# Two-layer transformer kernel: other unit slots in the second attention, compact keys and values, Sinkhorn scalings taken into the logarithms between turns

## Chip, cores and metric

The kernel runs on one core of a Trainium2 chip. The metric is the device time of one execution in microseconds. Engines are named as in the profile: PE (TensorE), DVE (VectorE), ACT (ScalarE), POOL (GpSimd) and SP (SyncE, which here only issues DMAs).

## What is computed

896 tokens (8 batches b of 112) of width 256, fp32, go through two layers: attention over a context of 375 keys, and an expert layer in which each token uses 2 of 8 experts. Layer 0 routes by 20 Sinkhorn iterations, layer 1 by a softmax. The reference, cut:

```python
def _sinkhorn(cost, n_iters=20, epsilon=0.05):
    la = cost / epsilon
    for _ in range(n_iters):
        la = la - logsumexp(la, axis=-1, keepdims=True)
        la = la - logsumexp(la, axis=-2, keepdims=True)
    return jnp.exp(la)

def _L0_ffn_ref(x, gate_W, W_gate, W_up, W_down):      # xf: tokens x 256
    pi = _sinkhorn(-(xf @ gate_W.T)); _, top_idx = top_k(pi, 2)
    y = silu(g) * u @ W_down                           # of every expert; F = 1024
    for k in range(2):
        out = out + y[top_idx[:, k], n_ar] * pi[:, k:k + 1]

def _L1_xattn_ref(q, k, v, ...):                       # 16 heads of 16
    scores = einsum('bhqd,bhkd->bhqk', qh, kh) * scale
    out = einsum('bhqk,bhkd->bhqd', softmax(scores), vh)
    return concat @ Wo + bo

x = x + _L0_xattn_ref(_layernorm(x), ctx, ctx, ...)    # one head of 256
x = x + _L0_ffn_ref(_layernorm(x), ...)
x = x + _L1_xattn_ref(_layernorm(x), ctx, ctx, ...)
x = x + _L1_ffn_ref(_layernorm(x), w1, w2, router_w)   # F = 512
```

## The kernel before

Each engine has one program, written in the order in which it runs; semaphores (`S("name")`) order the engines among each other. The stages, by the trace of before: first attention and the splitting of the first expert weights into two fp16 parts (0 to 72 us), the first router together with the key and value projections of the second attention (72 to 151), four expert phases over 21 tiles of 128 gathered rows (162 to 354), second attention (361 to 516), second router (516 to 527), two expert phases and the final gather (530 to 650).

**Router 0 and pieces.** The logits `la` are exponentiated to `pi`, and a turn (`sink_turn`, L1309) finds row scalings `rr` and column scalings `cc` by products alone: six VectorE steps, with a column sum by TensorE (`colsum`, L695) before the last. After each of 3 segments of 6 turns the scalings are taken in: ScalarE takes their logarithms (each change between Ln and Exp is a table load), VectorE adds them to `la`, ScalarE makes `pi` anew, and only then does the next turn begin (L1326 to L1331). Between the column sums TensorE does `piece(n)` (L660), four to a batch of the context: two products for keys (L668), one and a half for values (L674: parts with two and with one product), and with the last part the correction of the keys' low fp16 part (L681). ScalarE takes each piece out of PSUM into `khi`, `klo` and `vst`; `kv_out(b)` stores them to HBM for the second attention, keys in four strips (high part twice, ones once for all batches from `kones`, low part) and values widened to 32 columns a head with a column of ones. Before the buffers of a batch are used again, its stores have to have landed. Three pieces run AHEAD of the turns, one behind each column sum, 23 to 27 behind the last one ahead of the rank product (L708 to L717), 28 to 31 after it.

**From the mask to the experts.** VectorE makes the mask of the two chosen experts, TensorE counts and ranks (L708, L712, L715, L717), VectorE makes from it the tiles' expert numbers `te` and the hot vectors (L1380), TensorE the inverse (L729), GpSimd gathers the tiles' rows (L521), TensorE turns them (L743) and multiplies with the weights (L774). TensorE loads each tile's expert number into a register (`reg_load`, TENSOR_LOAD in the profile): READ_FIRST = 4 before the inverse, READ_THEN = 8 behind it, the other 9 in `turn_x`. The weights come in chunks by `chunk_in` through the two halves of `stage`; those of the next phase begin behind the last `kv_out`.

**Second attention.** It runs in rounds b; in round b TensorE makes, by pairs of heads, the scores of batch b + 1 (L895), from which VectorE takes row maxima (L1526), and the transposed and shifted scores of batch b (L906), which ScalarE exponentiates (L1142); after each four heads come products with the values (L921). Three PSUM banks hold scores. The rest of a batch's work is cut into units, whose places are a table: `UNITS` gives for a head h the unit and for which batch, relative to the round, it is done. TensorE does it behind the pair of h, VectorE or ScalarE at head h + 1. The units: xnT1 and xnT2 (transposes of normalised rows), q (L849), place0/1 (q into strips, L857), shift0/1 (maxima into q, L864), avT (L868), cat (L872), wo (output projection, L877), logits (L881). Each unit uses one of two PSUM banks in turn. `normal` and `spread` are VectorE's steps of the layer norms, `root1` and `q_parts` GpSimd's steps for them and for q.

## Time and profile before

| | us |
|---|---|
| median of 3 runs | 649.63 (649.54 to 649.86) |
| the profiled execution | 651.96 |
| its span in the trace | 650.2 |
| PE, DVE, ACT, POOL busy | 542.6, 423.2, 316.0, 125.8 |
| mean granted clock of TensorE | 0.845 |

A row of a timeline or of the chain begins with its start and its duration in us; times in the table of stretches are busy times. The granted clock is given as a share of 2.4 GHz: 0.50 is the 1.2 GHz level. DMA is the mean busy share of 16 DMA engines. "issue" in the chain is time in which an engine waited for nothing that the profile shows. Busy time of TensorE includes the modelled ends of its pipelined products, so that starts of neighbouring rows tell its pace.

### The profile page before, as it was taken

How to read it: one execution, taken by the hardware profiler on the slowest of the kernel's cores; microseconds unless marked ns; L12 is line 12 of the kernel's file. 1: busy time of each engine (PE TensorE's matmuls, PEld its weight loads, DVE VectorE, ACT ScalarE, POOL GpSimd, SP SyncE). 2: the span in 40 equal slices, each digit the busy share in tenths (PEclk: the TensorE clock that was granted, in tenths of full speed). 3: DMA queues.
4: the chain of work that ended last, by engine and by line, in shares of the span. 5: the costliest groups of instructions: out<-in, count | busy, mean ns of one | idle time of the engine just before them, and what ended most of it. 6: DMA issues, size and time to landing. Idle time of an engine off the chain costs nothing.

```text
span 650.2 us, 13170 instructions
## 1 busy us (share of the span) xinstructions
PE 542.6 (83%) x3993; PEld 369.5 (57%) x3993; DVE 423.2 (65%) x1168; ACT 316.0 (49%) x751; POOL 125.8 (19%) x155
## 2 busy tenths in 40 slices
PE   6987688771999999999997499999988449999990
PEld 5865444441666566666664267767766236666650
DVE  3688555550677688788786477788882346774554
ACT  1456454450788555464554035555564017873320
POOL 4111200004700000000466100111100047102440
PEclk9989655575899999999999558999995559999995
DMA  8645543457554344445463932333331226521116
GB/s 233 203 165 168 210 154 131 161 180 247 161 164 139 110 142 150 142 121 172 139 204 122 222 129 66 110 106 104 97 120 29 88 72 195 129 91 35 57 66 186
DMA packets 35933, 89.77 MB, mean 138 GB/s; under 512 B 4584, under 2 KB 23472, under 8 KB 35840
## 3 DMA queue, kind: packets, MB, share of 16 engines
q1 hardware_dynamic: 31840, 77.94, 38.5%
q0 software_dynamic: 4032, 11.02, 5.8%
q8 instruction: 38, 0.62, 0.4%
q14 instruction: 23, 0.19, 0.1%
HBM read 68.10 MB, written 22.38 MB: 139 GB/s over the span
## 4 chain that ended last, share of the span: by engine, by line
PE 65%; DVE 18%; issue 6%; DMA 6%; ACT 3%; POOL 1%; SPq 1%; POOLq 0%; DVEq 0%; ACTq 0%
PE bank L774 25%; PE bank L797 11%; DVE region L1526 6%; PE bank L785 4%; PE bank L921 2%; PE bank L674 2%; DMA region<-normal_rows,gi 2%; PE bank L849 2%; PE bank L743 2%; PE bank L895 1%; DMA keys<-region 1%; PE bank L877 1%; PE bank L906 1%; PE bank L697 1%; PE bank L598 1%
## 5 line engine op out<-in xcount | busy, mean ns | idle before, releaser
L774 PE MATMUL bank<-whi,region 128*128 x504 | 172.8, 385 | 0.0
L1229 DVE SCALAR_TENSOR_TENSOR wlo<-stage,whi 128x768 f16<-128x768 f32 x96 | 91.3, 958 | 17.0 <-ACT whi L969 16.5
L1090 ACT ACTIVATE sg<-bank 128x256 f32<-128x256 f32 x126 | 48.4, 384 | 104.3 <-PE bank L774 103.8
L774 PE MATMUL bank<-wlo,region 128*128 x252 | 97.1, 385 | 0.0
L1422 DVE SCALAR_TENSOR_TENSOR hh<-bank,sg 128x256 f32<-128x256 f32 x126 | 53.2, 423 | 59.8 <-ACT sg L1090 52.6
L528 POOL DMA_INDIRECT token_results<-region,si x42 | 47.9, 1140 | 209.3 <-DVE region L1436 208.4
L969 ACT ACTIVATE whi<-stage 128x768 f16<-128x768 f32 x96 | 80.5, 847 | 0.1
L1142 ACT ACTIVATE region<-bank 125x336 f32<-125x336 f32 x128 | 54.9, 454 | 47.2 <-PE bank L906 45.6
L774 PEld LDWEIGHTS bank<-whi,region 128*128 128x128 f16 x504 | 50.0, 99 | 48.5 <-issue 3.1
L1526 DVE TENSOR_REDUCE region<-bank 112x1 f32<-112x375 f32 x128 | 65.1, 538 | 9.8 <-PE bank L895 9.1
L797 PE MATMUL bank<-whi,hThi 128*128 x252 | 68.8, 273 | 1.0 <-DVE hTlo L1428 0.8
L797 PE MATMUL bank<-whi,hTlo 128*128 x252 | 68.7, 273 | 0.0
L797 PE MATMUL bank<-wlo,hThi 128*128 x252 | 68.7, 273 | 0.0
L521 POOL DMA_INDIRECT region<-normal_rows,gi x42 | 42.2, 1006 | 103.1 <-DVE gi L1386 91.0
L1428 DVE TENSOR_TENSOR hTlo<-bank,hThi 128x256 f16<-128x256 f32 x126 | 52.3, 415 | 2.3 <-ACT hThi L1097 2.3
L785 PE MATMUL bank<-ident,hh 128*128 128x128 f32 x252 | 48.4, 274 | 1.1 <-DVE hh L1422 0.9
L1097 ACT CAST hThi<-bank 128x256 f16<-128x256 f32 x126 | 47.1, 374 | 3.9 <-PE bank L785 3.9
L895 PE MATMUL bank<-wlo,region 64*112 64x375 f16 x128 | 40.9, 390 | 6.6 <-DVE region L1526 6.6
L785 PEld LDWEIGHTS bank<-ident,hh 128*128 128x128 f32 x252 | 34.0, 141 | 19.0 <-DVE hh L1422 2.8
L906 PE MATMUL bank<-region,wlo 64*125 64x112 f16 x384 | 42.3, 246 | 1.0 <-ACT region L1142 1.0
L1436 DVE SCALAR_TENSOR_TENSOR region<-bank,region 128x256 f32<-128x256 f32 x84 | 34.9, 416 | 2.4 <-PE bank L797 2.3
L774 PEld LDWEIGHTS bank<-wlo,region 128*128 128x128 f16 x252 | 25.0, 99 | 17.2 <-issue 0.8
(234 smaller groups left out, 863.2 us busy)
## 6 DMA issues: line engine op xcount, KB each, us to landing
stage<-in_wst SPq DMA_DIRECT2D x48, 768.0 KB, 4.2
values<-region SPq DMA_DIRECT2D x8, 750.0 KB
wlo<-keys SPq DMA_DIRECT2D x8, 750.0 KB, 11.3
region<-values SPq DMA_DIRECT2D x8, 750.0 KB
keys<-region SPq DMA_DIRECT2D x24, 187.5 KB
whi<-token_results SPq DMA_DIRECT2D x16, 224.0 KB, 5.5
normal_rows<-xn SPq DMA_DIRECT2D x2, 896.0 KB, 6.3
normal_rows<-xn SPq DMA_DIRECT2D x8, 224.0 KB, 3.1
```

The lines of the kernel that those rows point to most:

```text
L528: pool.indirect_dma_start(out=y_dram, out_offset=bass.IndirectOffsetOnAxis(ap=si[:, s:s + 1], axis=0), in_=yacc[:, s, :], in_offset=None). ...
L774: last = pe.matmul(pb[par][:, :], st[:, s, k, :], mvg[:, w, ds(off + k * 2 * FC, 2 * FC)], start=(n == 0), stop=(n == 3 * KD - 1))
L785: last = pe.transpose(pb[2 + par][:, k * 128:(k + 1) * 128], hh[:, par, k * 128:(k + 1) * 128], ident[:])
L797: last = pe.matmul(pb[4 + par][:, 0:D], st[:, par, k, :], mvg[:, w, ds(off + KD * 2 * FC + k * D, D)], start=(n == 0), stop=(n == 3 * (FC ...
L906: last = pe.matmul(pb[3 + n % 2][0:KC, j * T:(j + 1) * T], kpk[r:r + 64, b % 3, g, j * KC:(j + 1) * KC], qpk[r:r + 64, b % 3, g, :], start ...
L969: nc.scalar.mul(whi[:, c[0], ds(c[1] * EW + half * (EW // 2), EW // 2)], stage[:, v, half * (EW // 2):(half + 1) * (EW // 2)], WSCALE).the ...
L1090: nc.scalar.activation(sg[:, par, :], pb[par][:, 0:FC], ACT.Silu, scale=1.0 / WSCALE).then_inc(S("silu_ready"), 1)
L1142: nc.scalar.activation(eT[:, n % (2 * HP), :], pb[3 + n % 2][0:KC, 0:NKC * T], ACT.Exp, scale=DK ** -0.5).then_inc(S("e_ready"), 1)
L1229: nc.vector.scalar_tensor_tensor(wlo[:, w, at], stage[:, v, half * (EW // 2):(half + 1) * (EW // 2)], WSCALE, whi[:, w, at], ALU.mult, ALU ...
L1422: nc.vector.scalar_tensor_tensor(hh[:, par, :], pb[par][:, FC:2 * FC], 1.0 / WSCALE, sg[:, par, :], ALU.mult, ALU.mult).then_inc(S("h_read ...
L1428: nc.vector.tensor_tensor(hTlo[:, par, :, :].rearrange("p k n -> p (k n)"), pb[2 + par][:, 0:FC], hThi[:, par, :, :].rearrange("p k n -> p ...
L1526: nc.vector.tensor_reduce(amax[:, half, g, at:at + 1], pb[n % 3][0:T, 0:KEYS], AX.X, ALU.max).then_inc(S("max_ready"), 1)
```

## The change

Three parts:

- In router 0 a segment's last scalings go to `taken_r` and `taken_c`, and the next turn runs on the old `pi` with `taken_c`. During its column sum VectorE adds the logarithms to `la`; ScalarE then writes the new `pi` or `pi2`, which are used in turns, from the segment's second turn on; `back_c` takes `taken_c` out of the column scalings there. The loop is written out. Behind two of the column sums (`BARE`) TensorE does no piece.
- The order of pieces and register loads: 3 loads before the inverse in layer 0 and none right behind it, the others ahead of the tiles' transposes; pieces 25 and 26 behind the rank, 27 to 31 behind the inverse. ScalarE waits for the stores only at tile 6 (`khi`, `klo` and `vst` lie behind the first six tiles). Two weight chunks are issued between the stores.
- Keys go to HBM once for each of their two parts, values without ones and zeros. The ones come straight from the input to SBUF. GpSimd copies each batch's values to their wide places (`widen`). The table of units changes.

```diff
-READ_FIRST, READ_THEN = 4, 8
+READ_FIRST, READ_THEN = (3, 4), (0, 8)
+BEFORE_RANK, BEFORE_INVERSE = 25, 27
+SHARED_FROM = 6
+BARE = tuple(2 + SINK_TURNS * (j + 1) for j in range(SINK_SEGS - 1))
-UNITS = {0: ("xnT2", -2), 2: ("shift1", 0), 3: ("logits", -2), 4: ("avT", -1), 5: ("xnT1", 2), 7: ("cat", -1),
-         8: ("q", 2), 9: ("wo", -1), 10: ("shift0", 1), 12: ("place0", 2), 14: ("place1", 2)}
+UNITS = {0: (("xnT2", -2),), 2: (("shift1", 0),), 3: (("logits", -2),), 6: (("avT", -1), ("xnT1", 2)), 8: (("cat", -1),),
+         10: (("wo", -1), ("q", 2)), 12: (("shift0", 1), ("place0", 2)), 14: (("place1", 2),)}
...
+                if b in (1, 2):
+                    chunk_in(E + b - 1, b - 1, E + b - 2)
...
+            def widen(b):
+                pool.wait_ge(S("v_in"), 16 * (b + 1))
+                if b >= 2:
+                    pool.wait_ge(S("av_ps"), (b - 1) * QUADS)
+                pool.tensor_copy(vpk[:, b % 2, :, :].rearrange("p j (h w) -> p (j h) w", w=2 * DK)[:, :, 0:DK],
+                                 vraw.rearrange("p (n w) -> p n w", w=DK)).then_inc(S("v_sb"), 1)
...
+                    done = AHEAD
                     for n in range(SINK_ITERS):
                         colsum(n + 1)
-                        piece(n + AHEAD)
-                    for n in range(SINK_ITERS + AHEAD, 4 * B - 4):
+                        if n not in BARE:
+                            piece(done)
+                            done += 1
+                    for n in range(done, BEFORE_RANK):
                         piece(n)
...
+                    def take_in(j):
+                        dve.wait_ge(a_out, j * 3 + 7)
+                        ch(nc.vector.tensor_tensor(la[:], la[:], over_e(log_r), ALU.add))
+                        nc.vector.tensor_tensor(la[:], la[:], over_b(log_c[:]), ALU.add).then_inc(a_in, 1)
...
+                            if last:
+                                nc.vector.reciprocal(taken_c[:], pb[0][0:T, 0:E]).then_inc(a_in, 1)
+                                dve.wait_ge(a_in, j * 2 + 6)
+                            else:
+                                ch(nc.vector.reciprocal(cc[:], pb[0][0:T, 0:E]))
+                            if j and k == 1:
+                                ch(nc.vector.tensor_tensor(cc[:], cc[:], back_c[:], ALU.mult))
+                                dve.wait_ge(a_out, (j - 1) * 3 + 8)
+                                scaled = pi2 if scaled is pi else pi
...
-                    if h == 15 and 0 <= b - 1 < B:
+                    if h == 14 and 0 <= b - 1 < B:
                         normal(b - 1, 1)
```

TensorE's order from the rank product to the first transposes, before: `ctT,wk` are key products, `wv,ctT` value products, `region,nid` corrections.

```order
L715 MATMUL bank<-msk,ones 112x8
L717 MATMUL bank<-mh,lower 112x64
L668 MATMUL bank<-ctT,wk 128x375 x2
L674 MATMUL bank<-wv,ctT 125x256 x3
L681 MATMUL bank<-region,nid 128x375 x2
L725 TENSOR_LOAD te x4
L729 MATMUL bank<-region 128x21 x16
L733 TENSOR_LOAD te x8
L743 MATMUL bank<-ident,region 128x128 x4
```

And after, the same stretch of TensorE:

```order
L743 MATMUL bank<-msk,ones 112x8
L745 MATMUL bank<-mh,lower 112x64
L693 MATMUL bank<-ctT,wk 128x375
L699 MATMUL bank<-wv,ctT 125x256 x2
L753 TENSOR_LOAD te x3
L757 MATMUL bank<-region 128x21 x16
L699 MATMUL bank<-wv,ctT 125x256
L706 MATMUL bank<-region,nid 128x375 x2
L693 MATMUL bank<-ctT,wk 128x375 x2
L699 MATMUL bank<-wv,ctT 125x256 x3
L706 MATMUL bank<-region,nid 128x375 x2
L777 MATMUL bank<-ident,region 128x128 x4
```

Most of the projections that stood between rank and inverse now stand between inverse and transposes, and eight loads have gone from there.

TensorE in a full round of the second attention, before, from the pair of heads 8 and 9 to the end of the pair of heads 10 and 11 (`wlo,region` scores, `region,wlo` shifted scores, `region 32x112` values, `xnT,wq` q, `wo,region` output projection, `ident,region` x4 shift0):

```order
L921 MATMUL bank<-region 32x112 x12
L849 MATMUL bank<-xnT,wq 128x112 x4
L877 MATMUL bank<-wo,region 112x256 x2
L895 MATMUL bank<-wlo,region 112x375
L906 MATMUL bank<-region,wlo 125x112 x3
L895 MATMUL bank<-wlo,region 112x375
L906 MATMUL bank<-region,wlo 125x112 x3
L864 MATMUL bank<-ident,region 128x112 x4
```

After, from the values of the pair of heads 8 and 9 to the scores of the pair of heads 12 and 13:

```order
L954 MATMUL bank<-region 32x112 x12
L903 MATMUL bank<-ident,region 128x112 x2
L928 MATMUL bank<-wlo,region 112x375
L939 MATMUL bank<-region,wlo 125x112 x3
L928 MATMUL bank<-wlo,region 112x375
L939 MATMUL bank<-region,wlo 125x112 x3
L908 MATMUL bank<-wo,region 112x256 x2
L880 MATMUL bank<-xnT,wq 128x112 x4
L928 MATMUL bank<-wlo,region 112x375
L939 MATMUL bank<-region,wlo 125x112 x3
L928 MATMUL bank<-wlo,region 112x375
L939 MATMUL bank<-region,wlo 125x112 x3
```

Cat stands behind the values, the output projection and q behind the pair of heads 10 and 11, with the projection first.

## Rows read from the trace of the kernel before

**Rows 1.** Table of stretches: from:to, length; busy PE, PEld, DVE, ACT, POOL; clock, DMA share, GB/s.

```profile
82.00:129.00 47.00, 38.61 (x91) 20.32 (x91) 26.84 (x122) 23.31 (x44) 0.00 (x0) 0.50 0.46 150
...
357.00:394.00 37.00, 26.05 (x173) 18.23 (x174) 20.10 (x54) 8.76 (x18) 4.19 (x8) 0.50 0.59 158
```

**Rows 2.** Timeline of PE, column sums of the turns.

```profile
92.90 0.54 PE L697 MATMUL bank<-cl,ones 112*112 112x8 f32 x2
...
97.41 0.54 PE L697 MATMUL bank<-cl,ones 112*112 112x8 f32 x2 [0.37 <-DVE cl L1314]
...
102.32 0.54 PE L697 MATMUL bank<-cl,ones 112*112 112x8 f32 x2 [2.47 <-DVE cl L1314]
...
113.10 0.54 PE L697 MATMUL bank<-cl,ones 112*112 112x8 f32 x2
...
118.27 0.41 PE L697 MATMUL bank<-cl,ones 112*112 112x8 f32 x2
...
128.90 0.54 PE L697 MATMUL bank<-cl,ones 112*112 112x8 f32 x2 [0.16 <-DVE cl L1314]
```

**Rows 3.** Timeline of all engines between the last turn and the experts.

```profile
133.64 2.84 PE L668 MATMUL bank<-ctT,wk 128*128 128x375 f32 x4 [0.82 <-ACT region L1023]
...
139.08 0.53 PE L708 MATMUL bank<-msk,ones 112*112 112x8 f16 x8
...
139.95 1.50 PE L668 MATMUL bank<-ctT,wk 128*128 128x375 f32 x4
...
143.74 1.29 DVE L1380 TENSOR_TENSOR region<-iota,low 112x1024 f16<-112x1024 f16 x2
...
160.63 0.66 PE L743 MATMUL bank<-ident,region 128*128 128x128 f32 x2 [8.91 <-DMA region<-normal_rows,gi]
```

**Rows 4.** Chain of work that ended last: start, duration, what.

```profile
145.05 5.53 issue
150.59 1.15 PE bank L729 x16
...
153.71 8.10 DMA region<-normal_rows,gi
...
162.55 2.63 PE bank L774 x6
...
167.58 1.29 PE bank L774 x6
...
529.04 3.31 DMA region<-normal_rows,gi
```

**Rows 5.** Table of stretches, one steady round of the second attention.

```profile
436.77:451.86 15.09, 13.63 (x211) 10.47 (x211) 12.95 (x38) 8.71 (x22) 2.08 (x4) 1.00 0.34 105
```

**Rows 6.** Groups by form, same round: busy us, mean ns, idle before, releaser.

```profile
L488 POOL TENSOR_TENSOR region<-region 128x224 f16<-128x224 f32 x1 | 0.6, 609 | 0.1
...
L1497 DVE TENSOR_TENSOR region<-bank,bq 128x224 f32<-128x224 f32 x1 | 0.4, 392 | 1.2 <-PE bank L849 1.2
```

**Rows 7.** Timeline of PE, second attention: values at both clocks, q, output projection.

```profile
391.21 1.35 PE L921 MATMUL bank<-region 125*32 125x112 f32 x24
...
396.15 0.78 PE L921 MATMUL bank<-region 125*32 125x112 f32 x24
...
436.70 1.15 PE L849 MATMUL bank<-xnT,wq 128*128 128x112 f32 x8
...
437.68 1.03 PE L877 MATMUL bank<-wo,region 128*112 128x256 f32 x4
```

**Rows 8.** Timeline of ACT and DVE: a batch's low keys; first use of the last pi.

```profile
92.68 1.04 ACT L1023 ACTIVATE region<-bank,bk 128x375 f16<-128x375 f32 x2
...
132.13 0.23 DVE L1335 SCALAR_TENSOR_TENSOR pi<-pi 112x64 f32<-112x64 f32 x1 [0.21 <-DVE cc L1331]
```

**Rows 9.** Register loads, first router before the inverse, second router behind it: ns min/median/max.

```profile
L725 PEldq TENSOR_LOAD <-te x4: 742/1510/1880, 144.7 to 149.0; - x4
...
L733 PEldq TENSOR_LOAD <-te x8: 296/302/308, 526.5 to 529.0; - x8
```

More of the change, by code:

```diff
@@ L90, in unit_order @@
         for h in range(HEADS):
[L91 to L94 removed]
+            yield from units_here(b, h)
 UNIT_ORDER = list(unit_order())
 UNIT_AT = {unit: at for at, unit in enumerate(UNIT_ORDER)}
[L101 to L108 removed]
 def build(nc, a):
@@ L181, in build @@
         slotv = sb("slotv", [T, B, E])
+        pi2 = sb("pi2", [T, B, E])
+        taken_r = sb("taken_r", [T, B])
+        taken_c = sb("taken_c", [T, E])
+        log_r = sb("log_r", [T, B])
+        log_c = sb("log_c", [T, E])
+        back_c = sb("back_c", [T, E])
         rr = sb("rr", [T, B])
@@ L1161, in _ @@
                         av_out(b - 1)
[L1162 to L1163 removed]
+                    for name, of in units_here(b, h - 1):
+                        unit(name, of)
             routing(1)
@@ L1319, in routing, with give_back @@
+                    def give_back():
+                        ch(nc.vector.reciprocal(back_c[:], taken_c[:]))
                     ch(nc.vector.memset(cc[:], 1.0))
-                    sink_turn(2)
-                    start, per = ch.now, 5 * SINK_TURNS + 2
-                    with dve.Fori(0, SINK_SEGS) as j:
-                        ch.enter(j, per, start)
+                    sink_turn(2, pi, cc, rr)
+                    ch(nc.vector.reciprocal(cc[:], pb[0][0:T, 0:E]))
+                    scaled = pi
@@ L1330, in routing @@
-                        dve.wait_ge(a_out, j * 3 + 8)
-                        ch(nc.vector.memset(cc[:], 1.0))
-                    ch.leave(per, SINK_SEGS, start)
+                            n, last = j * SINK_TURNS + (3 + k), k == SINK_TURNS - 1
+                            meanwhile = None
+                            if j and k == 0:
+                                meanwhile = lambda: take_in(j - 1)
+                            elif j and k == 1:
+                                meanwhile = give_back
```

149 lines of the change are left out of this document (78 added, 71 removed).

## The prediction

> **What bounds the kernel now.** The views in the order read: the table by stretches, the chain of work that ended last, then the timelines of the two places where the chain leaves the expert matrix products. In the experts (from 162 to 354 us and from 533 us on) the chain is TensorE's alone; the change only moves register loads there, so I leave them at zero. Two other places are touched.
>
> The first is the first router with the projections of the second attention, 82 to 162 us. The granted clock is 0.50, the 1.2 GHz level [rows 1]. What sets the time is a ring: VectorE's six small steps of a Sinkhorn turn, TensorE's column sum, back to VectorE, one turn each 2.16 us, as the five from 102.32 to 113.10 show [rows 2]. Twice the ring stands still, from 97.41 to 102.32 and from 113.10 to 118.27 [rows 2]. Behind the last turn come, in a row, six pieces of projections up to the rank product at 139.08 [rows 3], four more pieces and four register loads up to the inverse at 150.59, and the wait for the gathered rows [rows 4]. The reader should see that loads, not arithmetic, fill 145.05 to 150.59: the chain calls it "issue".
>
> The second is the second attention, up to 486 us. A steady batch takes 15.09 us: TensorE is busy for 13.63 and VectorE for 12.95, so neither is full [rows 5]. Of VectorE's 2.1 us of idle time 1.2 lie before it takes q [rows 6]. The cause is one spot: q and output projection stand behind each other on TensorE (2.0 us, from 436.70 to the end of the second, [rows 7]), and VectorE has no scores to reduce meanwhile.
>
> **Part 1: scalings taken in while turns go on.** The two standstills cost (4.91 - 2.16) + (5.17 - 2.16) = 5.8 us over a plain turn [rows 2]. Now VectorE begins the next turn from taken_c at once, and the logarithms go to la between that turn's colpart and its column sum. New on the ring is one 112x8 multiplication for each of two takings, 0.25 us each, a sixth of VectorE's 1.5 us in a turn; back_c and the two additions stand where VectorE waits for TensorE anyway, and cost nothing as long as ScalarE's logarithms are there. At the first taking they are. At the second, the piece before them comes one turn later than before, since a turn without a piece went by; its table load then ends some 2.2 us behind the start of the column sum, and I add 0.5. Gain 5.8 - 0.5 - 0.5 = 4.8 us; bounds 3.8 and 5.3.
>
> At the last taking nothing covers. Before, it took 3.2 us from the column sum at 128.90 to pi's first use at 132.13 [rows 2, 8]. In the new order ScalarE first has piece 19 with both low halves of keys; in the same constellation earlier these end at 93.72, 0.8 us behind the column sum at 92.90 [rows 2, 8]. Then a table load, logarithms, a table load and the exponential follow, 3.2 us together: 4.0 us, 0.8 more. The mask is ready 7.3 us behind the last column sum, where it was 6.5.
>
> **Part 2: pieces up to the rank.** Before, pieces 22 to 27 stood there: two key products, six value products, two corrections. Two key products take 2.6 us to the next product at the low clock (133.64, [rows 3]), 1.3 each; a value product by its columns 0.9, a correction 0.6: 9.2 us, and with a wait for ScalarE of 0.8 the measured 139.08 - 128.90 = 10.2. Now pieces 20 to 24: three key products, three value products, one correction, 7.2 us, with the column sum and the wait 8.1. The clock rose before 139.95, where the same two key products took 1.50 instead of 2.84 [rows 3]; a little of that may come earlier. I take 7.9; 7.3 (the mask decides) to 8.2. Gain 2.3 (2.0 to 2.9); the 0.8 of part 1 is in it, since TensorE still comes later than the mask.
>
> **Part 3: from the rank to the inverse.** Before 11.5 us [rows 3, 4]. The hot vectors end at 145.03, so the data alone need 6.0 us [rows 3]; beyond it stood four pieces and four loads. Now two pieces (1.5 us at the high clock, 3.0 at the low one) and three loads stand there. The loads of before took 0.7 to 1.9 us while keys and values were being stored; in the second router eight took 0.30 each [rows 9]. Three at 0.7 end ahead of the hot vectors: 6.1 us, a gain of 5.4. With slow pieces and 1.5 us a load it is 8.7, a gain of 2.8. The other loads follow in the experts ahead of the transposes, where nine of them are hidden behind products already.
>
> The Trainium skill ("DMA: Bandwidth & Descriptors", the table of latencies) gives a tensor_load a floor of about 600 ns. The second router's lie under that and the first's above, so the measured ones stand. By the page's figure three loads are 1.8 us, an estimate, and the inverse would still wait for the hot vectors: the same sum.
>
> **Part 4: from the inverse to the experts.** Before, TensorE read eight registers while the gather took 8.10 us on the chain, against 3.31 in the second router [rows 4]: the last batch's keys and values and two weight chunks were in the queues. The change halves the stored values, drops one of three key stores and the 1500 KB of ones, and issues the two chunks at batches 1 and 2. Rows should land 4 to 5 us behind the inverse. In their place stand pieces 27 to 31 with two waits for ScalarE, by the products above 8.7 us at the low clock and 5.4 at the high one, against 8.9 before (151.7 to the first transposes at 160.6). I take 7.8. Besides, TensorE now comes out of dense work: the first tile's six products took 2.63 us, later ones 1.29 [rows 4], and I count on half of the 1.3. Gain 1.1 + 0.6 = 1.7, from 0.2 to 4.
>
> First place: 4.8 + 2.3 + 5.4 + 1.7 = 14.2 us.
>
> **Part 5: units at other slots.** TensorE's work of a batch stays 13.6 us, VectorE's 13. What moves: q goes from head 8 to 10 behind the output projection, avT and cat each one pair later, shift0 beside place0 (the second piece of the order). VectorE now adds the output projection (0.8 us) while TensorE multiplies q. I went through a batch, pair by pair: its two maxima take VectorE 1.0 us, the scores of a pair TensorE 0.6, and q and output 1.0 each. VectorE's idle time falls from 2.1 to some 1.0 us, 0.2 of that new, because normal stands one maximum nearer to GpSimd's root (14 for 15). So a batch takes 14.0 us. TensorE's 13.63 is the floor, a gain of 1.46 [rows 5]; the lower bound is nothing. Five batches have the full set: 5 x 1.1 = 5.5 us, bounds 0 and 7.3.
>
> **Part 6: compact keys and values.** Each value tile now passes GpSimd (widen), 768 columns. The nearest row is q's subtraction, 0.61 us for 224 [rows 6]; by columns up to 2.1 us. It stands behind a batch's root and ahead of q_parts, which has to wait some 7 us longer for q: hidden, and only from 7 us on is that cover gone. The memsets of ones stand ahead of the first root, behind the results' gather. SP waits for v_sb a batch ahead of need. Keys come in four DMAs for one, 1.1 us more of SP's time, and behind them stand results that are needed some 20 us later. Zero.
>
> **Sum.** 14.2 + 5.5 = 19.7 us off the profiled execution's 651.96 (span 650.2): 632.3. The median of the runs is 649.63, 2.3 below the profiled one, so 649.6 - 19.7 = **629.9 us**.
>
> **Rivals.**
> - Attention unchanged: the idle time moves to the pair behind q, where output, q, a pair's scores, values, shift0 and place0 make one run of TensorE. For it: neither engine was full before either. Against: VectorE has 0.8 to do inside the run. 649.6 - 14.2 = 635.4.
> - The ring still stands at the takings, since ScalarE's logarithms queue behind pieces. For it: the slack at the second is negative. It gives back part 1: 634.7.
> - Slow router: loads at 1.5 us, pieces at the low clock, a cold start: 0.3 + 2.6 + 1.5 less: 634.3.
> - GpSimd's copies hold VectorE up, six times by as much as two q subtractions, 1.2 us: 7.3 us, 637.2. Against: the VectorE steps near a copy read PSUM or a single tile. The rule behind it is the Trainium skill's ("SBUF — State Buffer", on the shared port pair: the loser "fully blocks"); no row here shows it.
> - Slower: TensorE's clock. It was at the low level from 357 to 394 us with TensorE busy for 26 of 37 us, and through the Sinkhorn turns at 38.6 of 47 [rows 1]. The 24 value products take 1.35 us there and 0.78 at the high level [rows 7]; by that ratio a batch's 13.6 us become 23.6, 8.5 over today's 15.1. If the new order leaves the low level later, it decides from the third batch on: three cost 25.5, and the time is 635.4 + 25.5 = 660.9. Against: the new order makes TensorE denser.
>
> **How the numbers follow.** Forecast 0.62; attention unchanged 0.13; ring still stands 0.07; slow router 0.09; GpSimd 0.05; clock 0.04. The forecast's own terms reach from about 625 to 636; the rivals up to 637.2 are let in: **625.0 to 638.0**. Faster by over 0.2% (1.3 us, about what a measurement of this kernel can tell from no change) 0.95, within it 0.01, slower 0.04.
>
> **What would show each step.** Part 1: column sums 2.2 to 2.9 us apart at the takings; 4.9 again says it fell. Part 2: rank about 8 us behind the last column sum. Part 3: inverse 6 us behind the rank, TENSOR_LOADs under 1 us. Part 4: the first transposes wait for ScalarE, not for a DMA. Part 5: batches 14 us apart, VectorE not idle before q. Part 6: values never wait for widen. It would be wrong above all if the clock fell in the attention, or if the pieces behind the inverse ran cold and long.

## The result: 619.4 us, and the profile after

The changed kernel takes 619.37 us (median of 4 runs, 617.69 to 621.04) where the kernel before took 649.75 in the same comparison; the ratio is 0.9523, with a 95% interval of 0.9482 to 0.9564. The profiled execution took 620.57 us, its span 618.5. Forecast were 629.9 us and 625 to 638: the direction was right, the gain half as large again, 30.4 us for 19.7.

Where it came from is read by cutting both traces at the same instructions of TensorE: the last column sum, the rank product, the first q of the second attention, shift1 (first in round 1), the last logits. The lengths between them, in us:

| kernel | to last column sum | to rank | to first q | to shift1 of round 1 | rounds 1 to 5 | round 6 | to last logits | to the end |
|---|---|---|---|---|---|---|---|---|
| before | 128.90 | 10.18 | 226.28 | 34.88 | 75.18 | 13.76 | 26.72 | 134.3 |
| after | 123.47 | 7.39 | 219.77 | 32.76 | 69.72 | 11.43 | 20.51 | 133.4 |
| gain | 5.4 | 2.8 | 6.5 | 2.1 | 5.5 | 2.3 | 6.2 | 0.9 |

The first three columns and rounds 1 to 5 were in the forecast; 2.1 + 2.3 + 6.2 + 0.9 = 11.5 us were not.

**The turns.** Timeline of PE after, column sums; it answers [rows 2]:

```profile
99.11 0.46 PE L722 MATMUL bank<-cl,ones 112*112 112x8 f32 x2
101.18 0.54 PE L722 MATMUL bank<-cl,ones 112*112 112x8 f32 x2 [1.61 <-DVE cl L1351]
103.61 0.54 PE L722 MATMUL bank<-cl,ones 112*112 112x8 f32 x2 [0.21 <-DVE cl L1351]
...
112.22 0.54 PE L722 MATMUL bank<-cl,ones 112*112 112x8 f32 x2
114.60 0.54 PE L722 MATMUL bank<-cl,ones 112*112 112x8 f32 x2 [1.83 <-DVE cl L1351]
...
123.47 0.48 PE L722 MATMUL bank<-cl,ones 112*112 112x8 f32 x2
```

No standstill is left: 101.18 to 103.61 and 112.22 to 114.60 are 2.4 us each, where 4.91 and 5.17 stood. At the second taking VectorE waited for the logarithms until 112.63, some 0.4 us, most of it beside the column sum.

**From the rank to the experts.** The chain of work after; it answers [rows 4]:

```profile
130.86 0.92 PE bank L736 x8
...
136.64 1.29 PE bank L757 x16
...
139.91 7.78 DMA region<-normal_rows,gi
147.73 0.69 PE bank L777 x2
148.42 2.56 PE bank L805 x6
...
153.03 1.29 PE bank L805 x6
```

The inverse comes 5.8 us behind the rank (11.5 before). The gather of the second tile's rows, which is the one on the chain, still takes 7.78 us (8.10 before), and the first tile is still cold, 2.56 us. The pieces behind the inverse run cold too: the two key products take 2.84 us, as at the 1.2 GHz level in [rows 3], and the granted clock was 0.50 from 130.6 to 144.2 us.

```profile
140.03 2.84 PE L693 MATMUL bank<-ctT,wk 128*128 128x375 f32 x4 [0.44 <-ACT region L1056]
```

The third tile's products begin at 153.03, where they began at 167.58 [rows 4]: 14.55 us.

**A round.** Table of stretches after, the same columns as [rows 5]:

```profile
411.28:425.23 13.95, 13.49 (x214) 10.68 (x211) 13.23 (x39) 8.88 (x23) 2.85 (x5) 1.00 0.30 70
```

TensorE is busy for 13.49 of 13.95 us, VectorE for 13.23: both full.

**Round 6 and the tail.** Table of stretches, first before (round 6, then shift1 to the last logits), then after:

```profile
475.42:489.18 13.76, 11.93 (x183) 8.87 (x181) 10.00 (x27) 7.50 (x19) 0.55 (x1) 0.91 0.49 157
489.18:515.90 26.72, 19.42 (x170) 13.44 (x169) 6.30 (x23) 7.70 (x20) 1.10 (x2) 0.50 0.05 13
```

```profile
453.11:464.54 11.43, 10.56 (x183) 8.06 (x180) 10.12 (x27) 7.35 (x19) 0.80 (x2) 1.00 0.01 2
464.54:485.05 20.51, 13.97 (x173) 9.60 (x169) 6.26 (x23) 7.89 (x21) 1.10 (x2) 0.76 0.10 28
```

The column to read is the clock. Before, it fell from 1.00 to 0.50 at 486.8 us, within round 6, and the whole tail ran at 1.2 GHz; after, it fell at 475, ahead of the last output projection only. The page's line of the granted clock in 40 slices shows the same, first before, then after:

```profile
PEclk9989655575899999999999558999995559999995
```

```profile
PEclk9966556577999999999999558999998569999995
```

### The profile page after: what moved, and what is told of

It reads as the page before. It is cut to its first block, busy times and chain, and to the rows that moved or that the text cites. A ratio compares the mean times of both kernels' runs of the same rounds, so it can differ in the third digit from the quotient of the medians.

```text
span 618.5 us, 13060 instructions
## 1 busy us (share of the span) xinstructions
PE 530.9 (86%) x3993; PEld 364.3 (59%) x3993; DVE 424.7 (69%) x1166; ACT 317.2 (51%) x751; POOL 130.1 (21%) x163
## 4 chain that ended last, share of the span: by engine, by line
PE 70%; DVE 14%; issue 4%; DMA 4%; ACT 4%; POOL 1%; SPq 1%; POOLq 0%; DVEq 0%; ACTq 0%
PE bank L805 26%; PE bank L828 12%; PE bank L816 4%; PE bank L954 3%; DVE region L1583 3%; PE bank L928 3%; PE bank L939 2%; DMA region<-normal_rows,gi 2%; PE bank L777 2%; PE bank L699 2%; PE bank L908 2%; PE bank L880 1%; PE bank L888 1%; DMA whi<-token_results 1%; PE bank L623 1%
## 5 line engine op out<-in xcount | busy, mean ns | idle before, releaser
L939 PE MATMUL bank<-region,wlo 64*125 64x112 f16 x384 | 40.5, 235 | 0.9 <-DVE region L1561 0.8
```

Of the source, the lines that this page charges most:

```text
L939: last = pe.matmul(pb[3 + n % 2][0:KC, j * T:(j + 1) * T], kpk[r:r + 64, b % 3, g, j * KC:(j + 1) * KC], qpk[r:r + 64, b % 3, g, :], start ...
```

## The experiments

**Which part carries what.** Four kernels with one part done alone or undone. `b_units` is the kernel before with the new `UNITS`, `units_here` and `normal` at head 14; `a_oldunits` the changed one with these undone; `b_turns` the kernel before with the new Sinkhorn loop (and `BEFORE_RANK = 28`); `b_compact` the kernel before with the compact stores, the ones from the input and `widen`. Their diffs are the parts of the diff above; for `a_oldunits`:

```diff
-UNITS = {0: (("xnT2", -2),), 2: (("shift1", 0),), 3: (("logits", -2),), 6: (("avT", -1), ("xnT1", 2)), 8: (("cat", -1),),
-         10: (("wo", -1), ("q", 2)), 12: (("shift0", 1), ("place0", 2)), 14: (("place1", 2),)}
+UNITS = {0: (("xnT2", -2),), 2: (("shift1", 0),), 3: (("logits", -2),), 4: (("avT", -1),), 5: (("xnT1", 2),), 7: (("cat", -1),),
+         8: (("q", 2),), 9: (("wo", -1),), 10: (("shift0", 1),), 12: (("place0", 2),), 14: (("place1", 2),)}
-                    if h == 14 and 0 <= b - 1 < B:
+                    if h == 15 and 0 <= b - 1 < B:
```

> The kernel before with the new table of units alone (and normal at head 14). Theory SLOTS: in the changed kernel the second attention gained 2.2 us in its round 0, 5.5 in rounds 1 to 5, 2.3 in round 6 and 6.1 in the rounds behind it, all from the slots: a denser round 6 lets TensorE keep the 2.4 GHz level until the last logits. It expects 649.7 - 16 = 633 to 634 us, shift1 to shift1 13.95 us in rounds 1 to 5 and some 30 us from there to the last logits, where it was 40.5. Rival ELSEWHERE: the tail stayed at the high level because the attention came 15 us earlier, or because keys and values were compact; the slots alone then give rounds 1 to 5 only, 5.5 to 7.7 us: 642 to 644 us, and the clock falls in round 6 as before.

> The changed kernel with the old table of units (and normal at head 15). SLOTS expects the whole second attention back at its old length, 619.4 + 16 = 635 to 636 us, with the clock falling in round 6. ELSEWHERE expects the tail to keep the high level: 619.4 + 5.5 to 7.7 = 625 to 627 us.

> The kernel before with the Sinkhorn turns of the changed one alone (scalings taken in while turns go on; behind two column sums no piece, these two come before the rank). The last column sum should come 5.4 us earlier, as in the changed kernel, but the rank product is held by eight pieces where six stood; each is 1.1 to 1.3 us, so 2 to 2.6 us are given back: 646 to 647 us. The rival, that the mask and not the pieces sets the rank, gives all 5.4 less 0.8: 645.

> The kernel before with compact keys and values alone (three stores a batch, ones straight from the input, GpSimd widens the values). The prediction put these at nothing: 649 to 650 us. The rival: fewer bytes in the queues shorten the first router's gather (8.1 us on the chain) and its register loads (1.5 us each): 3 to 5 us, 645 to 647. A third: GpSimd's copies hold VectorE up, slower by up to 7 us.

Measured against 650.91 us before: b_units 631.88 (ratio 0.9703, 0.9681 to 0.9726), a_oldunits 631.75 (0.9711, 0.9678 to 0.9744), b_turns 650.03 (0.9988, 0.9967 to 1.001), b_compact 642.10 (0.9852, 0.9814 to 0.989). The stages of their traces:

| kernel | to last column sum | to rank | to first q | to shift1 of round 1 | rounds 1 to 5 | round 6 | to last logits | to the end |
|---|---|---|---|---|---|---|---|---|
| b_units | 128.51 | 9.18 | 227.06 | 32.64 | 68.50 | 11.43 | 19.88 | 133.1 |
| a_oldunits | 124.23 | 7.38 | 217.87 | 34.69 | 76.38 | 12.77 | 20.73 | 133.5 |
| b_turns | 123.31 | 12.93 | 228.24 | 34.69 | 75.18 | 13.94 | 26.72 | 134.5 |
| b_compact | 129.07 | 9.19 | 222.83 | 34.98 | 76.38 | 12.78 | 20.58 | 134.0 |

Each line is one execution, and the two columns ahead of the first q scatter. Their sum, from the last column sum to the first q, is steadier: 236.1 to 236.5 us in five traces of kernels that are the same up to there (before, b_units and three of the next group), 241.2 in b_turns and 232.0 in b_compact.

Four things follow. The slots alone give 19 us, nearly all in the attention; rounds 1 to 5 make 6.7 of it. The slots are not the only thing that holds the clock: b_compact and a_oldunits have the old table, and their tail is as short as that of the changed kernel (clock down at 500.0 and 487.5 us, behind the tail's dense part). So b_units came out near what SLOTS said (633 to 634 us) and the tail of a_oldunits as ELSEWHERE said, its time between the two; that made the runs of the next group. b_turns and b_compact lie outside what was expected of them, the one slower, the other faster. A round is 0.24 us longer wherever values are compact (15.28 for 15.04, 13.94 for 13.70). And the new turns alone give nothing: 5.6 us earlier at the last column sum, but 2.75 longer from there to the rank, since eight pieces stood there for six, and 2.0 longer from the rank to the first q. There its chain goes through a store that had to land before its buffer was used again, and then through the register loads:

```profile
132.40 11.52 DMA keys<-region
...
145.59 5.50 issue
```

The chain of before has the same kind of store ahead of the inverse, which the prediction did not count:

```profile
134.09 9.45 DMA keys<-region
```

**What lets the clock fall in round 6.** The same stretch of round 6 (columns as above), in `before`, where the clock fell in it, and in `b_compact`, where it did not:

```profile
484.42:487.42 3.00, 1.63 (x30) 1.31 (x32) 2.92 (x11) 1.70 (x4) 0.55 (x1) 0.90 0.16 57
```

```profile
481.45:484.45 3.00, 1.63 (x38) 1.25 (x36) 2.92 (x11) 1.70 (x4) 0.55 (x1) 1.00 0.01 3
```

TensorE does the same there, 1.63 us of work in 3, since it waits 0.95 us for VectorE's maximum; in the 2.4 us up to the fall at 486.8 it is 1.03 us in both. Different are the traffic ahead of the stretch (DMA share 0.82 and 0.65 before, 0.21 and 0.00 in b_compact) and the place in time. The runs that part them, all on the kernel before:

```diff
 # b_late1 (b_late2: 3 for 2)
-                    for m in range(KD):
+                    for m in [m for _ in range(2 if of == 4 else 1) for m in range(KD)]:
...
 # b_filled, ahead of the scores of a pair
+                    if b == B - 2 and h == HEADS - 2:
+                        for _ in range(6):
+                            pe.matmul(pb[5][:, HP * T:HP * T + 64], ident[:], ident[:, 0:64], start=True, stop=True)
```

> The kernel before, with q of batch 4 multiplied twice over into the same bank: about 1 us more work for TensorE in a steady round, the result the same. In the kernel before and in b_turns the granted clock fell to 0.50 in round 6, right behind a sparse spot of TensorE (1.63 us busy of 3); in b_compact and a_oldunits the spot was the same to the hundredth and the clock held until the last output projection. Theory PLACE: the same sparse spot lets the clock fall or not by where in time it lies since the clock rose. 1 us later than before it lies as in the two that held, and the kernel gets faster by 5 to 6 us although it works 1 us more: 644.5 to 646. Rival TRAFFIC: the wide keys and values (DMA share 0.82 and 0.65 at the start of round 6) are what differs; they are the same here, the clock falls and the time is 651 to 652.

> As b_late1, but q of batch 4 three times: 2 us more work. PLACE expects no firm side here, since the spot then comes near the same place of the next stretch: it may fall again at about 652 us. TRAFFIC expects 652 to 653 us.

> The kernel before, with six idle products of 64 columns (0.7 us, into columns of the values' bank that nothing reads) in the sparse spot of round 6, ahead of the last pair's scores, where TensorE waited 0.95 us for a maximum. If idle time of TensorE there is what makes the clock fall, it holds until the last output projection: 6 to 7 us off, 643 to 645 us. If the traffic of keys and values does it, 650 to 651.

Measured against 651.04: b_late1 645.72 (0.995, 0.9912 to 0.9987), b_late2 647.16 (0.995, 0.9921 to 0.998), b_filled 646.10 (0.9923, 0.9898 to 0.9947). A kernel with 1 us more work is 5 us faster by the medians, 3 by the ratio. In its profile the sparse stretch and its traffic are there unchanged, and the clock holds, down only at 504 us:

```profile
482.61:485.61 3.00, 3.00 (x51) 2.15 (x49) 2.08 (x5) 1.58 (x4) 0.00 (x0) 1.00 0.34 112
485.61:488.61 3.00, 1.63 (x38) 1.25 (x36) 2.92 (x11) 1.69 (x4) 0.55 (x1) 1.00 0.16 55
```

Not in every execution: of ten, seven took 644.6 to 646.2 us and three 651.4 to 654.3, the second group being what TRAFFIC expected. b_late2 is mixed in the same way (five of ten at 645.5 to 646.9, the others 647.5 to 655.0; the profiled one, at 652.3, lost the clock at 489.9). The kernel before has two such fast executions in its 20, at 646.6 and 647.7. So the traffic by itself does not make the clock fall, and the place in time has a part. Counted from the clock's rise, the spot begins at 89.8 us in before and 90.0 in b_turns, where it fell, and at 90.5, 90.7 and 91.2 in b_late1, b_compact and a_oldunits, where it held. Filling the sparse spot instead, 0.7 us of idle products, gives 4.9 us, with all five executions at 645.0 to 648.5 and the spot at 89.6, where it was: TensorE's idleness at that place is what lets the clock fall. Its trace:

```profile
484.31:487.31 3.00, 2.59 (x34) 2.22 (x37) 2.97 (x11) 1.18 (x4) 0.55 (x1) 1.00 0.17 57
```

With the new slots there is no such spot: the sparsest 3 us of round 6 have 2.18 us of work, and TensorE's longest wait in it is 0.78. Whether that holds at another place was tried with the same edit on the changed kernel.

> The changed kernel with q of batch 4 multiplied twice over: 1 us more work in a round in which TensorE and VectorE are both nearly full. If the new slots hold the clock wherever they lie, all runs lie 0.9 to 1.2 us above the changed kernel, 620.5 us, and the clock falls behind the last logits but one as it does there. If it was luck of the place there too, some runs or all lie 5 to 7 us higher.

Measured: 621.47 us (619.07 to 622.46; ratio 0.9524, 0.946 to 0.9587). All four runs lie within 2 us of the 620.5 expected if the new slots hold the clock, none 5 to 7 higher; the round with the doubled q took 14.84 us, 0.9 more, and the clock fell at 479.0 us, ahead of the last output projection as in the changed kernel. Four runs are few, but on the kernel before the same edit moved the time by 5 us, and the traces of b_units, a_oldorder, a_wide, x_noshare and a_widen_late, all with the new table, agree: the clock fell 10.7 to 13.1 us behind the last shift1, in none of them in round 6.

**Order of the pieces.**

```diff
-READ_FIRST, READ_THEN = (3, 4), (0, 8)
+READ_FIRST, READ_THEN = (4, 4), (8, 8)
-BEFORE_RANK, BEFORE_INVERSE = 25, 27
+BEFORE_RANK, BEFORE_INVERSE = 28, 32
```

> The changed kernel with the pieces and register loads of the first router in nearly the old order: pieces up to 27 ahead of the rank, 28 to 31 ahead of the inverse, four loads ahead of it and eight behind. The prediction's parts 2 to 4 expect back 2.3 + 5.4 us less what the compact stores already shortened: the rank some 3 us later, the inverse 8 to 9 us behind it where it is 5.8; the gather then covers nothing more. 619.4 + 6 to 8 = 625.5 to 627.5 us. If the compact stores carried the gain of the first place (b_compact's rank to q was 3.4 us shorter than before), it is only 3 us: 622.5.

Measured: 624.98 us (0.96, 0.9583 to 0.9618), 5.6 us more than the changed kernel. The rank comes 3.4 us later (10.82 behind the last column sum) and the inverse 9.5 behind it where it is 5.8, so the inverse is 6.7 us later in all. The third tile's products begin only 3.1 us later, at 156.10. The chain names the first tile's rows here:

```profile
145.01 4.38 DMA region<-normal_rows,gi
```

The second tile's took 3.2 us. In the changed kernel the first tile's took 3.3 and the second's, issued beside two stores, 7.78. So what TensorE gains up to the inverse is partly given back: issued among stores, the gather is slower. Stores are not the only traffic that does it: in b_compact the last store was issued 4.7 us ahead of the gather, but two weight chunks stood beside it, and it took 8.13.

**Wide stores in the new order.** `a_wide` takes the compact stores out of the changed kernel; since wide tiles don't fit behind the first six tiles, ScalarE then waits for all stores ahead of the experts, as before. `x_noshare` puts back that wait alone:

```diff
-        at[0] = SHARED_FROM * 128
+        at[0] = 0
...
-                    if lay == 0 and s == SHARED_FROM:
-                        for u in range(2):
-                            act.wait_ge(S(f"kv_out{u}"), 16 * KV_PARTS * B // 2)
...
             routing(0)
+            for u in range(2):
+                act.wait_ge(S(f"kv_out{u}"), 16 * KV_PARTS * B // 2)
             experts(0)
```

> The changed kernel with wide keys and values as before (and ScalarE waiting for all stores ahead of the experts, as before, since the wide tiles don't fit behind the first six). Takes away what compact stores give in the new order. By b_compact the way from the last column sum to the first q was 4.4 us shorter, rounds 0.24 longer: 619.4 + 4.4 - 1.5 = 622.5 us, if the tail keeps its clock, as b_units did. If the compact stores only mattered because the old order was late, 619 to 620. Round lengths of 13.70 us are expected in both.

> The changed kernel with the stored tiles at the start of the region again, so that ScalarE waits for all stores ahead of the first tile, as before; keys and values stay compact. In a_wide that wait ended at 164.3 us where the changed kernel began its experts at 148.2. Theory WAIT: the new order brings the rows so early that the last stores become the bound; with compact stores they land some us behind the last piece at 146.3: experts at 152 to 157, 4 to 9 us slower than the changed kernel: 623 to 628 us. Theory BYTES: compact stores land in time anyway, 619 to 621 us.

Measured: a_wide 637.68 us (0.9814, 0.9771 to 0.9857), x_noshare 628.11 (0.9635, 0.9576 to 0.9693). The first missed by 15 us, the second lies at the upper edge of WAIT, and the chain says why. First x_noshare, then a_wide, from the last stores to the experts:

```profile
145.93 7.24 DMA keys<-region
153.24 0.38 ACT region L1107
153.71 0.44 DVE region L1457
154.28 2.74 PE bank L802 x6
```

```profile
147.40 16.88 DMA keys<-region
164.28 0.03 ACTq L1094
164.30 0.04 issue
164.34 0.38 ACT region L1095
```

The wait for the stores costs 628.1 - 619.4 = 8.7 us by the medians (the first q comes 6.3 us later in its trace), the bytes another 9.6. In a_wide the third tile's products begin at 171.33, 18.3 us later than in the changed kernel and later than before: the gain of the whole first place is gone. The same wait stood in the kernel before, right under the gather that its profile shows. In b_filled, which is the kernel before at that place, the profiled execution has it on the chain:

```profile
146.96 14.15 DMA keys<-region
```

It ends at 161.1 us, and the gather of [rows 4] ended at 161.8: two bounds within a microsecond, of which a chain names one.

**Which slots.** Only q and the output projection at their new place, avT, xnT1 and cat at the old ones:

```diff
-UNITS = {..., 6: (("avT", -1), ("xnT1", 2)), 8: (("cat", -1),), 10: (("wo", -1), ("q", 2)), ...}
+UNITS = {..., 4: (("avT", -1),), 5: (("xnT1", 2),), 7: (("cat", -1),), 10: (("wo", -1), ("q", 2)), ...}
```

> The changed kernel with only q and the output projection at their new place (head 10, with the projection first; shift0 at 12 with place0), while avT stands at 4, xnT1 at 5 and cat at 7 as before. It tells which slots shorten a round. If it is q and the projection, as the prediction said, a round is 13.94 us as in the changed kernel, 619 us. If avT and cat one pair later carry part of it, a round is 14.2 to 15: 621 to 626.

Measured: 626.16 us (0.9643, 0.9602 to 0.9683). A full round, by the table of stretches, is 14.37 us:

```profile
427.67:442.04 14.37, 13.45 (x213) 10.53 (x211) 13.33 (x39) 8.49 (x23) 2.86 (x5) 1.00 0.21 60
```

With the old table and compact values a full round takes 15.34 (the mean of 15.28 above has the shorter round 1 in it). Of these q and projection save 0.97 and the others 0.43. The prediction named the right spot; a third of the gain comes from the other units.

**GpSimd's copy.** Timelines of POOL and DVE in a round, first after, then b_units, which has no copy:

```profile
413.71 0.82 POOL L509 COPY region<-whi 125x768 f32<-125x768 f32 x1
414.04 0.64 DVE L1540 TENSOR_SCALAR xnb<-x,mv,rstd 112x256 f32<-112x256 f32 x1
```

```profile
427.54 0.41 DVE L1477 TENSOR_SCALAR xnb<-x,mv,rstd 112x256 f32<-112x256 f32 x1
```

```diff
                         if b + 1 < B:
+                            if b + 2 < B:
+                                pool.wait_ge(S("max_ready"), (b + 1) * HEADS + 6)
                             widen(b + 1)
```

> The changed kernel, with GpSimd waiting for the sixth maximum of the round before it copies the next batch's values (one wait added ahead of widen for batches 1 to 6; the same work). In the changed kernel that copy (0.82 us) lies beside VectorE's normalisation from SBUF to SBUF, which took 0.64 us there and 0.41 in b_units, and a round took 13.94 us against 13.70 in b_units: the same 0.24. Theory PORT: the two disturb each other, and later beside maxima out of PSUM the copy costs nothing: rounds of 13.70 us, 1.2 to 1.5 us off: 618. Rival: the difference comes from the values' way through another DMA pattern; then the round stays at 13.94 and the time at 619.4.

Measured: 618.64 us (0.9504, 0.9474 to 0.9534). The normalisation takes 0.40 us again and the round 13.70:

```profile
426.29 0.40 DVE L1542 TENSOR_SCALAR xnb<-x,mv,rstd 112x256 f32<-112x256 f32 x1
427.29 0.82 POOL L509 COPY region<-whi 125x768 f32<-125x768 f32 x1 [1.27 <-DVE region L1585]
```

```profile
419.19:432.89 13.70, 13.25 (x214) 10.59 (x210) 12.99 (x39) 8.78 (x23) 2.90 (x6) 1.00 0.28 71
```

PORT stands by the rows, and a_wide, which has no copy, has rounds of 13.70 too; the whole time moved by 0.7 us, which the intervals don't part from nothing.

**Filling idle time of TensorE.** Products of the identity by itself, read by nothing, where TensorE waits. In all of them the loop is

```diff
+            def warm(n):
+                for _ in range(n):
+                    pe.matmul(pb[0][:, 0:128], ident[:], ident[:], start=True, stop=True)
```

called as the expectations say. In a_ones_first and a_best2 the ones of the keys are split:

```diff
-                sp.dma_start(kpk[64 * s + 2 * DK:64 * s + 3 * DK, :, :, :].rearrange("p u g k -> p u (g k)"),
-                             a["kones"].unsqueeze(1).to_broadcast([DK, 3, HG * KEYS])).then_inc(S("kones_in"), 16)
+                sp.dma_start(kpk[64 * s + 2 * DK:64 * s + 3 * DK, 0, :, :].rearrange("p g k -> p (g k)"),
+                             a["kones"]).then_inc(S("kones_in"), 16)
...
             keys_in(1)
+            for s in range(2):
+                sp.dma_start(kpk[64 * s + 2 * DK:64 * s + 3 * DK, 1:3, :, :].rearrange("p u g k -> p u (g k)"),
+                             a["kones"].unsqueeze(1).to_broadcast([DK, 2, HG * KEYS])).then_inc(S("kones_more"), 16)
```

> The changed kernel with products of the identity by itself (128 columns, some 0.21 us each at 2.4 GHz, into a bank that is idle then, nothing reads them) where TensorE waits in the last output projection, the last logits and the second router: 3, 2, 12, 2 ahead of cat, output projection, normalised rows and logits of the last batch, 12 ahead of the rank, 8 ahead of the inverse, 10 ahead of the gathered rows. If idle time is what makes the clock fall there, it stays at 1.00 through 475 to 506 us, where it was 0.50, and the small chains run at half their time: about 2.5 us in the tail, 0.9 in rank and inverse, 2 in the first tiles: 5 to 6 us off, 614 us. If the clock falls all the same, the filling costs: 621 to 624.

> The changed kernel with 40 products of the identity (8.5 us at 2.4 GHz, nothing reads them) behind the last expert of layer 0, where TensorE was idle for 9.8 us, and 6 more ahead of the first placing of q (1.7 us idle). In the changed kernel the clock fell to 0.50 at 342 and rose at 376 us; TensorE was busy for 24 of the 27 us from the first q on. If the idle gap makes it fall, it stays at 1.00 and the stretch from the first q to shift1 of round 1 (32.8 us) shortens to some 25: 8 us off, 611. If it falls anyway, nothing: 619 to 620.

> The later copy of the values (0.7 us), the filling ahead of the second attention, and the filling of tail and second router again, better spread: behind the rank and between the register loads in place of 8 in a row ahead of the inverse, which ended 1.5 us behind the hot vectors, and 7 more while the rows are gathered. If each does its part: 619.4 - 0.7 - 8 - 5 = 605 to 607 us. If only the filling ahead of the attention holds, 611.

> a_warm_start with the ones of the keys split: the first batch's ahead, those of the other two behind keys 1, with a wait of its own in round 1. If the wait for the ones (2.15 us in a_best, and the clock falling behind it) is what kept the filling from its 8 us, the first scores come 2 us earlier, the clock stays at 1.00 through the stretch, and the time is 610 to 612 us. If other transfers (results, keys, a DMA share of 1.0 from 345 to 360 us) come late instead, the wait moves to them: 616 to 618.

> a_best with the same split of the ones. 616.0 in a_best; with the clock held from the end of layer 0's experts on: 607 to 610 us; if the wait moves to other transfers, 614 to 616.

| kernel | us | ratio to before |
|---|---|---|
| a_warm_tail | 620.01 | 0.952 (0.9487 to 0.9554) |
| a_warm_start | 618.68 | 0.9499 (0.9437 to 0.9561) |
| a_best | 615.98 | 0.9435 (0.9373 to 0.9498) |
| a_ones_first | 618.82 | 0.9496 (0.9462 to 0.953) |
| a_best2 | 613.91 | 0.9448 (0.9417 to 0.9479) |

The first missed: the clock fell three times all the same (477, 494 and 504 us), and the eight products ahead of the inverse ran late, on the chain:

```profile
491.95 1.48 issue
493.42 3.35 PE bank L686 x16
496.77 0.95 PE bank L765 x16
```

Spread otherwise (a_best), the clock held through tail and second router. Filling ahead of the attention missed too. TensorE stayed at 1.00 until 356 us (357 in a_best), but then waited for the ones, as a_best's timeline of PE shows,

```profile
357.83 0.84 PE L947 MATMUL bank<-wlo,region 64*112 64x375 f16 x3 [2.15 <-DMA wlo<-in_kones]
```

and with the ones split, which took that wait away, the clock fell at 356 to 358 us nevertheless: there TensorE's scores wait for VectorE's maxima, one by one. Whether more work or another order there would hold it I did not try. The clock is also not the main thing that sets the time there: from the first q to shift1 of round 1 the changed kernel has 25.7 us at the low level and takes 32.8 us; a_warm_start and a_best2 have 17.1 and take 32.1 and 31.4, so that 8.6 us less at the low level gave 0.6 and 1.4 us; a_best and a_ones_first have 20.5 and 23.9 and take 33.1 and 33.4, no gain. a_best2, with all three edits, has the lowest median, 613.9 us, and its interval lies just below that of the changed kernel; by the ratio a_best is as fast. That the ones' split has a part in it is not shown.

## Why the forecast held, and where it failed

- **Part 1, turns.** Forecast 4.8 us, measured 5.4: both takings at 2.4 us, pi's first use 4.05 us behind the last column sum for 4.0 forecast. The 0.5 us charged to the second taking for late logarithms was too much.
- **Part 2, rank.** Forecast 7.9 us behind the last column sum, measured 7.39: the mask, not the pieces, decides. b_turns shows the other side: without the new order of the pieces part 1 is worth nothing (650.03 us for 650.91).
- **Part 3, inverse.** Forecast 6.1 us, measured 5.8; the gain of 5.4 is 5.7. The register loads there took 0.88 us each at most, and those of the second router 0.30. The Trainium skill ("DMA: Bandwidth & Descriptors", "Latency and other measured facts") gives a tensor_load a floor of some 600 ns; the measured ones decide. The row has the three of the first router and four of the second:

```profile
L753 PEldq TENSOR_LOAD <-te x7: 302/305/882, 133.8 to 493.2; - x7
```

  Compact stores have a part in this gain: with them alone the inverse came 8.1 us behind the rank (b_compact), in the old order of pieces and loads.

- **Part 4, gather.** The total of the first place is right (third tile 14.55 us earlier, 14.2 forecast), but by luck. From the inverse to the third tile it was 16.99 us before and 16.39 after: part 4 gave 0.6 us of its 1.7, and parts 1 to 3 gave 1.4 more than forecast. "Rows should land 4 to 5 us behind the inverse" held for the first tile alone; the second tile's took 7.78 us on the chain. The first transposes waited for ScalarE as said, the second ones for the rows. The pieces behind the inverse ran mostly at the low clock, and the first tile was as cold as before (2.56 us for 2.63), where half of 1.3 us was counted on. And a condition was missing altogether: the gain needs the stores to be out of the way. With their wait put back the third tile comes 6.3 us later, with wide stores 18.3.
- **Part 5, attention.** The full rounds came out at 5.46 us for 5.5, which is luck in part: the slots alone gave 6.7 (b_units), a fifth more than forecast, and the copy of part 6, forecast at nothing, took 1.2 back. The step that failed is "Five batches have the full set: 5 x 1.1 = 5.5 us". It counts five rounds and stops there. Up to round 1 there were 2.1 us more, in round 6 2.3 and in the tail 6.2, and 0.9 behind it. The tail's 6.2 are TensorE's granted clock: b_compact, with the old slots and the clock held, gets 6.1 of them, and 1.0 of round 6. The other 1.3 of round 6 and the 2.1 up to round 1 come with the slots (a_oldunits, without them, has 12.77 and 34.69 us), in rounds that aren't full, which I had not gone through. The clock rose 25.7 us behind the first q for 29.3 before, but that is the smaller part of the 2.1: since 8.6 us less at the low level gave filled kernels 1.4 us there at most, 3.6 us less are worth at most 0.6, an estimate. The 0.9 stays open. That it was the kernel before that lost the clock within round 6, by where in time its sparse spot lay, is luck too: an edit of 1 us elsewhere won most of the tail's gain back (b_late1). The same mechanism stands in the prediction as a rival, with the wrong sign only: that a new order could leave the low level later. What speaks "against" there, that the order is denser, was the forecast that should have been drawn from it: the profile's line of the clock showed a low stretch at the attention's start and one at its end, and [rows 7] had the price, 1.35 us for 0.78.
- **Part 6, compact values.** "Zero" was wrong both ways. The copy cost 0.24 us a round, a fifth of what its rival charged, by the mechanism that the rival named, although the step held up reads a single tile, which the prediction had counted as safe; and the compact stores alone are worth 8.8 us: 4.4 from the last column sum to the first q (the gather did not get shorter, 8.13 us; the inverse came earlier) and, by the clock, 7.1 in round 6 and the tail, less the copies (10.4 us in the traces).
- **Parts don't add.** Alone, slots, stores and turns give 19.0, 8.8 and 0.9 us, undone from the changed kernel slots cost 12.4, wide stores (with the wait) 18.3 and the old order 5.6. The tail's 6 us are earned once, by whichever part comes first.

Of the rivals, the ring did not stand and the attention was not unchanged. Of the slow router two of three parts came, the pieces at the low clock and the cold start, but the loads were short and the hot vectors still decided the inverse. GpSimd's copy did hold VectorE up, by a fifth of the price. The clock left its low level sooner and fell later, not the other way round.

## What to carry to other kernels

Where a profile has stretches at half the granted clock, price every edit that makes TensorE denser or sparser just ahead of such a stretch: here 0.7 us of products, read by nothing, took 5 us off the kernel before. That filling pays only where the clock is what sets the time: ahead of the second attention it shortened the low stretch from 34 us to between 17 and 24 and gave 1.4 us at most. Cut two traces at the same instructions into stages, and forecast each stage, the half-filled rounds at both ends too. And before counting a shorter wait, look for the second one that ends within a microsecond of it: the chain names only the last.

## What the runs showed of the hardware that was not expected

- The clock's fall depends on where in time a sparse spot lies: the same 1.63 us of work in 3 us let it fall or not, and 1 us more work ahead of it made 7 of 10 executions 5 us faster. The Trainium skill ("TensorE: Matmul & The Clock Gate", "What's actually happening") says that the number of slow products at a kernel's start differs from run to run with the phase of the clock gate. These runs show the like in the middle of a kernel: 644.6 to 654.3 us for one and the same (b_late1).
- VectorE's step from SBUF to SBUF took 0.64 us beside GpSimd's copy and 0.41 alone, while maxima out of PSUM stayed at 0.54. The Trainium skill ("SBUF — State Buffer", "SBUF: two separate sides") has the pair of ports that VectorE and GpSimd share as an exclusive lock, with the loser blocked until the other is done. Direction and choice of the instruction agree. The size does not quite: the copy ran from 413.71 to 414.53 and VectorE from 414.04 to 414.68, so blocked to the end it would have been over at 414.94, by 414.53 + 0.41; spans on GpSimd are rough in the profile, so this difference may not mean much.
- A tile's gathered rows took 7.78 us (second tile) when they were asked for among stores, 3.2 when TensorE came 7 us later (a_oldorder), 8.13 with two weight chunks beside them (b_compact), and 3.35 in the second router, with no stores at all.
